# Value products and strips of squares issued in one run each, in a fused early-fusion transformer kernel

## What was changed

The three pieces of a group's value products follow one another without score products between them: after head 5 for the first group and after head 9 for the second. The nine products of the strips of squares stand together after head 5 of the first score stage. ScalarE copies the first two groups to `yraw` after the exponentials of heads 6 and 10, one head sooner than before. The instructions and their number are the same.

```diff
-                    def square_strips(b, columns):
-                        if columns[0] == 0:
-                            sq_ready.wait(pe, b)
-                            v_ready.wait(pe, b - 1)
-                            zt_ready.wait(pe, b - 3)
-                        for q in columns:
+                    def square_strips(b):
+                        sq_ready.wait(pe, b)
+                        v_ready.wait(pe, b - 1)
+                        zt_ready.wait(pe, b - 3)
+                        for q in range(WIN2):
                             s = q % 4
                             mm = pe.matmul(ps[STRIP * s:STRIP * (s + 1), BK4, 0:PATCHES],
...
-                        if q == WIN2 - 1:
-                            mm.then_inc(strips_mm.sem, 1)
+                        mm.then_inc(strips_mm.sem, 1)
...
-                    def values(b, i, g, k):
-                        if k == 0:
-                            exp_ready.wait(pe, b, 4 * g + 4)
-                            if g == 0:
-                                v_ready.wait(pe, b)
-                                de_ready.wait(pe, b - 1)
-                            else:
-                                pv_ready.wait(pe, b, g)
-                        _, nk, q0 = KTILES[k]
-                        col = sum(T - KTILES[n][2] for n in range(k))
-                        for s in range(4):
-                            h = 4 * g + s
-                            mm = pe.matmul(ps[STRIP * s:STRIP * (s + 1), BK6, q0:T], vaug[i][0:nk, k, h, :],
-                                           prob[0:nk, h % 8, col:col + T - q0], start=(k == 0), stop=(k == 2),
-                                           skip_group_check=True)
-                        if k == 2:
-                            mm.then_inc(pv_mm.sem, 1)
+                    def values(b, i, g):
+                        exp_ready.wait(pe, b, 4 * g + 4)
+                        if g == 0:
+                            v_ready.wait(pe, b)
+                            de_ready.wait(pe, b - 1)
+                        else:
+                            pv_ready.wait(pe, b, g)
+                        for k, (_, nk, q0) in enumerate(KTILES):
+                            col = sum(T - KTILES[n][2] for n in range(k))
+                            for s in range(4):
+                                h = 4 * g + s
+                                mm = pe.matmul(ps[STRIP * s:STRIP * (s + 1), BK6, q0:T], vaug[i][0:nk, k, h, :],
+                                               prob[0:nk, h % 8, col:col + T - q0], start=(k == 0), stop=(k == 2),
+                                               skip_group_check=True)
+                        mm.then_inc(pv_mm.sem, 1)
...
-                            if front and h in (5, 6):
-                                square_strips(b + 2, range(4) if h == 5 else range(4, WIN2))
+                            if front and h == 5:
+                                square_strips(b + 2)
...
-                            if att and h in (5, 6, 7, 9, 10, 11):
-                                values(b, i, h // 4 - 1, (h - 1) % 4)
+                            if att and h in (5, 9):
+                                values(b, i, h // 4 - 1)
...
-                            for k in range(3):
-                                values(b, i, 2, k)
+                            values(b, i, 2)
...
-                            if att and h in (7, 11):
-                                heads_out(b, h // 4 - 1)
+                            if att and h in (6, 10):
+                                heads_out(b, (h - 6) // 4)
```

## What the kernel has to compute

```python
tn = (t - mu) * rsqrt(var + EPS) * ln_gamma + ln_beta        # 196 patches, var from a sum of squares
h = concat([einsum('bnp,pd->bnd', tn, W) + b, txt])          # 324 x 192
q, k = rope(q), rope(k)                                      # 12 heads of 16
att = where(causal, einsum('bhqd,bhkd->bhqk', q, k) * scale, -inf)
att = softmax(concat([sink_col, att]))[..., 1:]
y = einsum('bhqk,bhkd->bhqd', att, v)                        # the value products
h = h + (y @ W_proj + b_proj) * rezero
logits = einsum('sd,btd->bst', sl, tok)                      # softmax over tokens and over slots
out = h + experts(dispatch, combine)
```

## The kernel as it stood

| | |
|---|---|
| time, median of three | 2919.38 us |
| span of the profiled execution | 2920.0 us |
| TensorE (PE) busy | 2694.3 us, 92% |
| VectorE (DVE) busy | 1737.9 us, 60% |
| ScalarE (ACT) busy | 1549.9 us, 53% |
| PE from 1000 to 2300 us | 1260.98 of 1300 us, granted clock 1.00 |
| line 513, value products | 285.6 us in all |
| line 446, strips, pieces of one step | 0.54 us and 0.85 us |
| one step (line 513's first piece to the next one's) | 1202.06 to 1239.38 us |
| PE waits for the maxima (L996), 800 to 1600 us | 8.3 us, 43 times |
| PE waits for `prob` (L719), 800 to 1600 us | 7.1 us, 19 times |

### Profiler output for the unedited kernel

The page is one execution under the profiler, slowest core; times in us unless marked ns, Lnnn a source line. Parts: engine busy times, 40 slices in busy tenths (PEclk is TensorE's granted clock), DMA queues, the critical chain, the costliest instruction groups (busy, mean ns, idle before and its releaser), DMA issues. The chain is left out here.

```text
span 2920.0 us, 72392 instructions
## 1 busy us (share of the span) xinstructions
PE 2694.3 (92%) x25078; PEld 1976.1 (68%) x25078; DVE 1737.9 (60%) x7898; ACT 1549.9 (53%) x3185; POOL 950.7 (33%) x1814
## 2 busy tenths in 40 slices
PE   6799999999999999999999999999999998699955
PEld 5577777777777777777777777777777775355522
DVE  7466666666666666666666666666666665211133
ACT  2466666666666666666666666666666654111100
POOL 3333333333333333333333333333333332000000
PEclk8899999999999999999999999999999997699988
DMA  4333333333333333333333333333333321699988
GB/s 108 94 96 93 95 99 99 99 98 98 98 96 98 98 97 98 97 96 97 98 98 97 96 98 94 96 94 96 95 94 95 99 81 40 191 318 319 290 240 286
DMA packets 380043, 355.46 MB, mean 122 GB/s; under 512 B 37820, under 2 KB 345021, under 8 KB 379678
## 3 DMA queue, kind: packets, MB, share of 16 engines
q1 hardware_dynamic: 342310, 292.68, 36.1%
q10 hardware_dynamic: 37368, 58.15, 6.4%
HBM read 194.45 MB, written 40.30 MB: 80 GB/s over the span
## 5 line engine op out<-in xcount | busy, mean ns | idle before, releaser
L996 DVE CUSTOM_DVE_ANT_0 ps<-ps,late 128x325 f32<-128x325 f32 (+2 forms) x2304 | 748.5, 395 | 7.9 <-PE ps L474 4.0
L719 ACT ACTIVATE prob<-ps 128x590 f32<-128x590 f32 x768 | 500.8, 660 | 182.4 <-PE ps L497 168.0
L431 PE MATMUL ps<-window_w,xp 108*98 108x193 f32 x2304 | 497.4, 334 | 0.6 <-DVE window_w L953 0.6
L474 PE MATMUL ps<-kst,qst 99*128 99x325 bf16 (+2 forms) x2304 | 330.8, 253 | 38.3 <-DVE negmax L996 31.4
L431 PEld LDWEIGHTS ps<-window_w,xp 108*98 108x98 f32 x2304 | 335.8, 165 | 3.7 <-issue 1.5
L474 PEld LDWEIGHTS ps<-kst,qst 99*128 99x128 bf16 (+1 forms) x2304 | 199.7, 106 | 184.0 <-DVE negmax L996 136.7
L996 DVE DVE_READ_ACCUMULATOR2_ANT negmax<- 128x1 f32 (+1 forms) x2304 | 317.3, 138 | 0.0
L513 PE MATMUL ps<-prob,vaug 128*32 128x324 f32 (+2 forms) x4608 | 285.6, 340 | 0.0
L672 PE MATMUL ps<-xt,wqk 97*128 97x324 f32 (+1 forms) x768 | 251.9, 451 | 1.7 <-ACT xt L719 1.7
L491 PE MATMUL ps<-qst,kst 102*128 102x295 bf16 x768 | 228.8, 298 | 25.4 <-ACT prob L719 22.4
L1188 POOL TENSOR_TENSOR rot<-by 128x324 f32<-128x324 f32 x64 | 56.4, 881 | 599.4 <-DVE by L1095 599.4
(11 more groups left out here) (215 smaller groups left out, 5599.1 us busy)
## 6 DMA issues: line engine op xcount, KB each, us to landing
xw<-in_x_dram SPq DMA_DIRECT2D x384, 189.0 KB
qst<-part SPq DMA_DIRECT2D x768, 60.8 KB
w<-in_L_ffn_fc_weight_dram ACTq DMA_DIRECT2D x32, 1152.0 KB, 10.5
kst<-part SPq DMA_DIRECT2D x384, 81.0 KB
w<-in_L_ffn_fc_weight_dram SPq DMA_DIRECT2D x32, 768.0 KB, 8.7
h_held<-h_new SPq DMA_DIRECT2D x64, 288.0 KB, 3.7
kst<-part SPq DMA_DIRECT2D x768, 20.2 KB
w<-in_L_ffn_fc_weight_dram SPq DMA_DIRECT2D x64, 192.0 KB, 10.7
```

The lines of the kernel that those rows point to most:

```text
L431: mm = pe.matmul(ps[0:TILE, BK7, half * (D + 1):(half + 1) * (D + 1)], xp[:, q, TILE * half:TILE * (half + 1)], window_w[:, q, :], start=( ...
L474: mm = pe.matmul(ps[0:nq, bk, col:col + keys], qst[i][0:MAX_ROW, h, q0:q0 + nq], kst[i][0:MAX_ROW, h, 0:keys], start=True, stop=True)
L719: return nc.scalar.activation(out_, in_, f, **kw)
L996: last = dve.tensor_tensor_reduce(out=ps[0:nq, bk, col:col + keys], in0=ps[0:nq, bk, col:col + keys], in1=late[0:nq, gone:gone + keys], sc ...
```

## Expected

TensorE bounds the transposed-score stage, ScalarE close behind; VectorE paces the first. Seams 0.8 us less 0.5 waiting, written as 0.35, less 0.05 for strips: net 0.3 us a step, 19 us over 62 steps, 2919 to 2900 us, range 2878 to 2915.

## Measured

New time over old: 0.9931, so faster.

The changed kernel takes 2900.27 us (median of four runs, 2896.36 to 2904.82) against 2919.97 us for the kernel before, measured beside it. The ratio is 0.9931, with a 95% interval of 0.9918 to 0.9944: 0.7% faster.

What follows compares the result with a forecast made beforehand.

Steps and rivals of the forecast that it cites:

- 0.41 us a group: Second score stage, TensorE: three value pieces take 1.62 us together, one run 1.21, so 0.41 us saved a group.
- the 0.8 us that the prediction used: Second score stage, TensorE: seams removed from the two groups that change, worth 0.8 us a step before waits.
- 2.6 us of work for ScalarE: From the start of head 6's scores, ScalarE's two exponentials and two copies need about 2.6 us, against some 2.1 of matmuls.
- 0.5 us of waiting: Before head 9's scores, which need head 7's exponential: 0.5 us of new waiting charged.
- 0.35 us: Second score stage: what is left a step of the 0.8 us from seams after 0.5 us of new waiting.
- one run gives nothing: First score stage: strips of squares in one run give nothing back, as VectorE sets the pace there.
- costs 0.05 us: First score stage: 0.05 us charged for the strip run, which stalls VectorE by about 0.2 us, mostly hidden.
- a wait of TensorE two heads later: First score stage: an existing TensorE wait, expected to hide most of VectorE's stall of about 0.2 us.
- the strongest way to the other side: Early yraw copy cancels the value runs' gain and strips stall VectorE 0.2 us a step: 2932 us; chance of slower 0.08.
- 19 were forecast: Whole loop: net 0.3 us a step of 37.3 us, over 62 full steps 19 us.
- The prediction's other case: Second score stage: ScalarE keeps up better than counted, 0.8 us a step gives 2870 us; no separate chance given.

## Review

### Why the prediction was right

The forecast was 2900 us, and 2900.27 were measured. The main cause of the gain is the value products of the first two groups of heads, now one run each instead of three pieces between score products. With these runs and the earlier copies to `yraw`, but the strips of squares in two pieces as before, the kernel took 2891.9 us against 2919.7 us before; with the strips alone in one run it took 2922.0 us, no gain. With the whole change but the copies at their old place it took 2873.8 us. So the value runs by themselves are worth some 46 us, and the earlier copy takes some 20 us of them back.

**What a seam costs.** A seam is a change from score products to value products and back. The prediction took the difference of busy times, 1.62 us for three pieces against 1.21 us for one run, which is 0.41 us a group. Two kernels with one more seam in a group, one at the first groups and one at the third, each showed 0.23 us a seam from start to start. About 0.08 us of it is the gap before the value products, which no busy time contains, and 0.15 us the piece's own start and end. Two seams a group are then 0.46 us and two groups 0.92 us a step, against the 0.8 us that the prediction used.

**What ScalarE takes back.** The prediction counted 2.6 us of work for ScalarE between the starts of the scores of heads 6 and 9, against 2.1 us of matmuls, and charged 0.5 us of waiting. The trace has 2.55 us between the two starts. Of these 0.29 us are a wait at head 9 for the exponential of head 7, and about 0.2 us a wait at head 8, which the view doesn't print: its scores begin 0.06 us after the exponential of head 6 ends, 0.63 us after head 7, where heads 10 and 11 are 0.44 us apart. So the size was right, but it is two waits, and the prediction had put all of it on the exponential of head 7. With the copies to `yraw` one head later, as before the change, only the one at head 9 went: the stage became 0.32 us shorter, and the kernel took 2873.8 us. With only the first copy later it took 2876.0 us, against 2895.3 us for the change measured beside it, so the copy ahead of head 7's exponential was worth some 20 us. The wait at head 8 stayed; with one short value piece put back between the scores of heads 6 and 7 it was gone, so it comes from the pieces that the change took away there.

**What was left.** From the transposes of `logit` to the routing products, a step took 14.58 us before and 14.16 after: 0.42 us saved. The prediction wrote 0.35 us, where its own terms give 0.32 (0.82 less 0.5); the slip is within its rounding. The seams' 0.92 us less 0.5 us of waiting are the 0.42 us measured.

**The strips.** The prediction said that one run gives nothing, since VectorE's row maxima pace the first score stage, and costs 0.05 us. In the changed kernel VectorE stalls by some 0.2 us before head 6 (1.18 us from head to head instead of 0.96). Most of it is made up before head 9, where VectorE had stalled before the change too (1.17 us from head 8 to head 9 then, 1.02 now). The prediction had expected a wait of TensorE two heads later to hide it; what the rows show is this stall of VectorE, three heads later. With the strips alone the stretch from the transposes of `z` to those of `logit` rose from 7.28 to 7.32 us, and TensorE's waits for the maxima from 10.4 to 15.1 us over 1000 us. The slowdown by the full 0.2 us a step, which the prediction named as the strongest way to the other side, did not happen.

**How near the number is by luck.** Between the first and the last copy to `xp`, the loop lost 23.6 us where 19 were forecast. The difference, 0.07 us a step, is mostly the seams, which were dearer than the 0.8 us a step put in. The experts' part behind the loop, which the change doesn't touch, took 4.8 us longer in that profile than in that of the kernel before, and 9.7 us less in a second one of the same changed kernel, whose median was 2895.3 us. The model of the loop held to within 5 us; that the medians agree to 0.3 us is chance.

**What the kernel could have had.** The prediction's other case, in which ScalarE keeps up and 0.8 us a step give 2870 us, was near: the change with the copies at their old place took 2873.8 us. With the value runs, the strips in two pieces, the later copies, and the routing's exponential into `dexp` behind that of head 0, it took 2846.5 us, ratio 0.9754 (0.9733 to 0.9774). In the kernel before, moving that exponential alone, with no matmul touched, gave 2889.8 us: TensorE's wait for ScalarE at head 2, 0.39 us before and 0.34 us in the changed kernel, was worth more than the change's net gain.

### What to carry to other kernels

When matmuls of different shapes alternate on a busy TensorE, price each seam by start-to-start times, with the gap before the piece, and group them only where TensorE sets the pace; where another engine does, grouping turns into waiting, and may starve that engine for a moment. Before a run is lengthened, list what the next engines must do between the results that it separates, in their own order: here one 0.43 us copy, put one head too early, took back some 20 us, about as much as the change brought. A long run can also cover a transfer by accident, so look for what it hides before moving it, and look for waits in start-to-start times too, since short ones aren't printed: here some 0.2 us a step.

### What the runs showed of the hardware

- Entering the 32-column value products from full-width score products left 0.12 us between starts instead of 0.04 us, and each piece cost a further 0.15 us. The Trainium skill, "TensorEngine Tiling (Array Packing)", section "Key Properties", says that changing the tiling mode, not just the tile, drains TensorE. The gap before the value products agrees with it, but no run here took the tiling away, so that the drain is the cause is argued, not shown. Nor do narrow products alone have the gap. The transposes of `dexp`, with 64 rows and 98 columns, followed the scores of head 8 after 0.13 us (1232.07 to 1232.20) in the changed kernel; the transposes of `lexp`, with 98 rows and 64 columns, followed those of head 6 after 0.04 us (1230.72 to 1230.76), no later than a next head's scores.
- The experts' part behind the loop, with the same program, took 406.2 us in one profile and 420.7 us in another, with the loop alike within 2.2 us. A difference of a few us in this launch is read better in the loop than in the whole time.
- The transfer of the maxima into `qst`, started on ScalarE's queue, held TensorE until 2.41 us after its issue in the run that moved the first value group behind head 6; in 1000 us it made 27 waits of together 13.5 us. In the changed kernel, with 2.88 us between issue and reader, none of TensorE's waits from 1000 to 2000 us was for this transfer.
